# Edge stage of a graph network: straight-line chunks in an even order, 44 early chunks, block numbers loaded ahead, VectorE's work in pieces

### What is the reference?

```python
def _L3_gnn_ref(x, edge_index, We1, be1, We2, be2, Wn1, bn1, Wn2, bn2):
    src = edge_index[0]
    dst = edge_index[1]
    e_in = jnp.concatenate([x[src], x[dst]], axis=-1)
    edge_new = _mlp(e_in, We1, be1, We2, be2)      # relu(h @ W1 + b1) @ W2 + b2
    agg = jax.ops.segment_sum(edge_new, dst, num_segments=x.shape[0])
    mesh_new = _mlp(jnp.concatenate([x, agg], axis=-1), Wn1, bn1, Wn2, bn2)
    return x + mesh_new
...
x = _layernorm(x + _L2_gnn_ref(x, ...), axis=-1)
x = _layernorm(x + _L3_gnn_ref(x, edge_index, ...), axis=-1)
```

### What was edited?

All 120 chunks of the edge stage become straight-line code. Direct and early chunks alternate evenly over the whole stage (76 D, 44 E) instead of DEDEDE with a direct rest. There are 44 early chunks instead of 48, and their gathers have the same starting thresholds, counted from the end of the pass. The block numbers are copied once into 32-bit words, and each engine loads those of the next chunk (TensorE) or of this one (VectorE, which uses them a chunk later) into one of two sets of registers while other work runs. TensorE waits for VectorE's one-hots just before the sums and no longer before the q products. VectorE's gathered rows come in four pieces instead of two and its one-hots in four instead of one, each piece followed by one accumulator add.

```diff
-EARLY = 48
+EARLY = 44
 EARLY_PAIRS = EARLY // 2
 DIRECT = CHUNKS - EARLY
-TURN = "DEDEDE"
-LOOPS = EARLY // TURN.count("E")
-PER_TURN = TURN.count("D")
-SPARE = DIRECT - PER_TURN * LOOPS
-assert EARLY % 2 == 0 and LOOPS * TURN.count("E") == EARLY and SPARE >= 0 and HOT == PER_TURN
+SLOTS = HOT = 3
+ORDER = "".join("D" if (u + 1) * DIRECT // CHUNKS > u * DIRECT // CHUNKS else "E" for u in range(CHUNKS))
+AT = {kind: [u for u in range(CHUNKS) if ORDER[u] == kind] for kind in "DE"}
+DEGREES = 6
+assert EARLY % 2 == 0 and len(AT["E"]) == EARLY and CHUNKS % 2 == 0
...
+EARLY_AHEAD = EARLY + 4
...
+        block_words = rows_flat[:, CH * P:CH * P + T].bitcast(I32)
...
-        def tile_blocks(eng, c, which="block"):
-
-            if (eng, which) not in block_regs:
-                block_regs[eng, which] = [eng.alloc_register(f"{which}{u}") for u in range(CH)]
-            eng.load(block_regs[eng, which], block_of[0:1, bass.ds(CH * c, CH)])
-            return [eng.snap(r, min_val=0, max_val=NB - 1) for r in block_regs[eng, which]]
+        def load_blocks(eng, spot):
+
+            regs = block_regs.setdefault((eng, spot.par), [])
+            if not regs:
+                regs.extend(eng.alloc_register(f"block{spot.par}_{u}") for u in range(CH))
+            eng.load(regs, block_words[0:1, bass.ds(CH * spot.chunk, CH)])
+
+        def loaded_blocks(eng, spot):
+            return [eng.snap(r, min_val=0, max_val=NB - 1) for r in block_regs[eng, spot.par]]
...
+            def __init__(self, u):
+                self.u, self.par, self.hot = u, u % 2, u % HOTS
+                self.direct = ORDER[u] == "D"
+                self.k = ORDER[0:u].count(ORDER[u])
+                self.slot, self.use = self.k % SLOTS, self.k // SLOTS
                 self.chunk = EARLY + self.k if self.direct else self.k
-                self.first = self.known and not x and i == 0 and h == 0
-                self.last = x == SPARE if SPARE else self.known and i == LOOPS - 1 and h == len(TURN) - 1
+                self.group = u // DEGREES if u // DEGREES < GROUPS else None
+                self.nodes = self.group is not None and u % DEGREES == DEGREES - 1
+                self.first, self.last = u == 0, u == CHUNKS - 1
...
+        def edge_turns(body):
+
+            for u in range(CHUNKS):
+                body(Spot(u))
...
-                        pool.wait_ge(S("tile_used"), turns_before(len(MODES)) - EARLY_TURNS * (EARLY - 2 * k - u // BURST) // 2)
+                        pool.wait_ge(S("tile_used"), turns_before(len(MODES)) - EARLY_TURNS * (EARLY_AHEAD - 2 * k - u // BURST) // 2)
...
-                    pool.wait_ge(S("edge_pre"), 2 * direct_at(k - HOT) + 2)
+                    pool.wait_ge(S("edge_pre"), 2 * AT["D"][k - HOT] + 2)
...
+                freed = spot.u - 4
+                if freed >= 0 and ORDER[freed] == "E" and Spot(freed).k + SLOTS < EARLY:
+                    early(Spot(freed).k + SLOTS)
...
             def sums_of(spot):
                 h = spot.par
                 for g, tiles in groups(P):
+                    if g == 0:
+                        wait(pe, S("hot_ready"), spot.u + 1)
                     wait(pe, S("added"), CH * (spot.u - 2) + tiles[-1] + 1)
...
-                blk = tile_blocks(pe, spot.chunk)
-                if not spot.x and spot.h == 0:
-                    wait(pe, node_kept, GROUPS if spot.nodes_done else spot.i)
+                if spot.first:
+                    pe.wait_ge(S("blocks_copied"), 1)
+                    load_blocks(pe, spot)
+                blk = loaded_blocks(pe, spot)
+                if spot.u % DEGREES == 0:
+                    wait(pe, node_kept, min(spot.u // DEGREES, GROUPS))
                 wait(pe, S("hot_turned"), spot.u + 1)
-                wait(pe, S("hot_ready"), spot.u + 1)
                 for g in range(2):
                     wait(pe, S("edge_pre"), 2 * spot.u + g - 3 + 1)
...
                     last.then_inc(S("q_given"), 1)
+                if not spot.last:
+                    load_blocks(pe, spot.after())
                 if not spot.first:
...
         def edge_dve(dve):
 
-            def hots(spot):
-                nc.vector.tensor_tensor(
-                    hot_ring[spot.hot],
-                    iota_bank.unsqueeze(1).to_broadcast([P, CH, P]),
-                    local[:, bass.ds(CH * spot.chunk, CH)].unsqueeze(2).to_broadcast([P, CH, P]),
-                    ALU.is_equal).then_inc(S("hot_ready"), 1)
-
-            chain(dve)(nc.vector.tensor_copy(iota_bank, iota[:, :]))
-            hots(Spot(0, 0))
-            chain(dve)(nc.vector.memset(acc[:, :], 0.0))
-            last_of = {u: tiles[-1] for g, tiles in groups(P) for u in tiles}
-
-            def gathered(spot):
-                h = spot.par
-                for g in range(2):
+            def hots(spot, first, tiles):
+                return nc.vector.tensor_tensor(
+                    hot_ring[spot.hot][:, first:first + tiles, :],
+                    iota_bank.unsqueeze(1).to_broadcast([P, tiles, P]),
+                    local[:, bass.ds(CH * spot.chunk + first, tiles)].unsqueeze(2).to_broadcast([P, tiles, P]), ALU.is_equal)
+
+            def gathered(spot, first):
+                g, h = first // 4, spot.par
+                if first % 4 == 0:
                     wait(dve, S("q_given"), 2 * spot.u + g + 1)
                     spot.wait_rows(dve, g)
-                    nc.vector.tensor_tensor(
-                        ring_e[:, h * CH + 4 * g:h * CH + 4 * g + 4, :].rearrange("p t e -> p (t e)"), spot.q_bank(g),
-                        spot.rows()[:, 4 * g:4 * g + 4, :].rearrange("p t f -> p (t f)"), ALU.add).then_inc(S("edge_pre"), 1)
-
-            def adds_of(spot, blk):
-                for u in range(CH):
-                    if u == 0 or last_of[u] != last_of[u - 1]:
-                        wait(dve, S("summed"), CH * spot.u + last_of[u] + 1)
-                    dst = acc[:, bass.ds(blk[u] * P, P)]
-                    wait(dve, S("added"), CH * spot.u + u)
-                    nc.vector.tensor_tensor(dst, psum_sum(spot.par, u, P), dst, ALU.add).then_inc(S("added"), 1)
+                return nc.vector.tensor_tensor(
+                    ring_e[:, h * CH + first:h * CH + first + 2, :].rearrange("p t e -> p (t e)"),
+                    spot.q_bank(g)[:, first % 4 * P:(first % 4 + 2) * P],
+                    spot.rows()[:, first:first + 2, :].rearrange("p t f -> p (t f)"), ALU.add)
+
+            last_of = {u: tiles[-1] for g, tiles in groups(P) for u in tiles}
+
+            def add(spot, blk, u):
+                if u == 0 or last_of[u] != last_of[u - 1]:
+                    wait(dve, S("summed"), CH * spot.u + last_of[u] + 1)
+                dst = acc[:, bass.ds(blk[u] * P, P)]
+                wait(dve, S("added"), CH * spot.u + u)
+                nc.vector.tensor_tensor(dst, psum_sum(spot.par, u, P), dst, ALU.add).then_inc(S("added"), 1)
+
+            chain(dve)(nc.vector.tensor_copy(block_words[0:1, :], block_of[0:1, :]))
+            dve.sem_inc(S("blocks_copied"), 1)
+            chain(dve)(nc.vector.tensor_copy(iota_bank, iota[:, :]))
+            hots(Spot(0), 0, CH).then_inc(S("hot_ready"), 1)
+            chain(dve)(nc.vector.memset(acc[:, :], 0.0))
 
             def body(spot):
-                if not spot.last:
-                    hots(spot.after())
-                if not spot.first:
-                    blk = tile_blocks(dve, spot.before().chunk)
-                gathered(spot)
-                if not spot.first:
-                    adds_of(spot.before(), blk)
+                adds = [] if spot.first else [(spot.before(), loaded_blocks(dve, spot.before()))]
+                for n in range(4):
+                    rows = gathered(spot, 2 * n)
+                    if n % 2:
+                        rows.then_inc(S("edge_pre"), 1)
+                    for prev, blk in adds:
+                        add(prev, blk, n)
+                for n in range(4):
+                    if not spot.last:
+                        one = hots(spot.after(), 2 * n, 2)
+                        if n == 3:
+                            one.then_inc(S("hot_ready"), 1)
+                    if n == 2:
+                        load_blocks(dve, spot)
+                    for prev, blk in adds:
+                        add(prev, blk, 4 + n)
                 if spot.last:
-                    adds_of(spot, tile_blocks(dve, spot.chunk))
-            edge_turns(dve, body)
+                    blk = loaded_blocks(dve, spot)
+                    for u in range(CH):
+                        add(spot, blk, u)
+            edge_turns(body)
```

More of the change, by code:

```diff
@@ L451, in gnn @@
         row_ring = [big[:, NP + k * CH * P:NP + (k + 1) * CH * P].rearrange("p (t f) -> p t f", f=P) for k in range(HOT)]
-        EARLY_SLOTS = TURN.count("E")
         early_ready = [big[:, NP + (HOT + k) * CH * P:NP + (HOT + k + 1) * CH * P].rearrange("p (t f) -> p t f", f=P)
```

(68 more changed lines are left out.)

### Where does the old version spend its time?

One profiled execution on the slowest core, in us unless ns is written; L12 is line 12 of the kernel. 1 busy time (PEld: TensorE's weight loads), 2 busy tenths in 40 slices (PEclk: granted clock), 3 DMA queues, 4 the chain that ended last, 5 costly groups with the idle time before them and its releaser, 6 DMA issues. The chain is left out here.

```text
span 4744.1 us, 82758 instructions
## 1 busy us (share of the span) xinstructions
PE 3831.3 (81%) x24237; PEld 3207.3 (68%) x24238; DVE 3403.9 (72%) x7886; ACT 2336.0 (49%) x3120; POOL 2688.5 (57%) x2706
## 2 busy tenths in 40 slices
PE   5888329989889989996997997899999267776665
PEld 3665117767777768774885884899999266666654
DVE  6877989978788788877775445678887166666645
ACT  0000316655555555544555555788888145555534
POOL 3777777776057777777740000005777755555673
PEclk8998659999999999997997997899999589889877
DMA  9910029989278728853897882246777354444432
GB/s 383 373 62 3 1 63 366 367 295 320 91 247 284 248 80 284 284 159 111 295 302 173 300 297 94 67 142 202 244 235 222 105 170 152 149 152 150 139 106 68
DMA packets 364823, 923.20 MB, mean 195 GB/s; under 512 B 114026, under 2 KB 138716, under 8 KB 364531
## 3 DMA queue, kind: packets, MB, share of 16 engines
q1 hardware_dynamic: 214722, 650.09, 41.4%
q10 hardware_dynamic: 58609, 180.13, 9.9%
q0 software_dynamic: 91200, 89.42, 8.1%
HBM read 705.69 MB, written 213.71 MB: 194 GB/s over the span
## 5 line engine op out<-in xcount | busy, mean ns | idle before, releaser
L1749 POOL DMA_INDIRECT edges_halves<-local,gather_idx x832 | 864.3, 1039 | 399.5 <-issue 246.8
L1686 POOL DMA_INDIRECT adj_t<-cell_val,cell_at x832 | 815.9, 981 | 321.4 <-issue 321.4
L1138 POOL DMA_INDIRECT x_fm<-table,gather_idx x384 | 404.3, 1053 | 812.2 <-PE ps L873 695.2
L866 PE MATMUL ps<-tiles_r,stage_r 128*128 128x512 f32 x2028 | 807.9, 398 | 40.5 <-ACT tiles_r L801 32.3
L1138 POOL DMA_INDIRECT big<-table,gather_idx x576 | 549.5, 954 | 356.9 <-DVE stage L1290 195.4
L1259 PE MATMUL ps<-big,stage 128*128 x1920 | 332.8, 332 | 260.9 <-DVE onehot L1274 115.9
L801 ACT CAST tiles_r<-onehot 128x1024 fp32r<-128x1024 f16 x338 | 354.9, 1050 | 295.4 <-DMA onehot<-adj_t 163.6
L1259 PEld LDWEIGHTS ps<-big,stage 128*128 128x128 f32 x1920 | 290.0, 233 | 308.4 <-issue 308.4
L706 DVE TENSOR_SCALAR_CACHE_REDUCE big<-ps 128x512 f16<-128x512 f16 (+2 forms) x724 | 430.0, 651 | 84.2 <-PE ps L658 74.6
L873 PE MATMUL ps<-stage,big 128*128 128x130 f32 x4046 | 467.2, 277 | 18.9 <-DVE big L1027 15.3
L866 PEld LDWEIGHTS ps<-tiles_r,stage_r 128*128 128x128 f32 x2028 | 385.9, 190 | 141.0 <-issue 27.0
(11 more groups left out here) (482 smaller groups left out, 8149.9 us busy)
## 6 DMA issues: line engine op xcount, KB each, us to landing
onehot<-adj_t SPq DMA_DIRECT2D x332, 512.0 KB
big<-adj_t SPq DMA_DIRECT2D x332, 512.0 KB
onehot<-adj_s SPq DMA_DIRECT2D x170, 512.0 KB
adj_t<-rows ACTq DMA_DIRECT2D x13, 6656.0 KB
adj_s<-big ACTq DMA_DIRECT2D x157, 512.0 KB
stage<-local_rows SPq DMA_DIRECT2D x120, 512.0 KB
big<-adj_s SPq DMA_DIRECT2D x84, 512.0 KB
x_fm<-adj_s SPq DMA_DIRECT2D x84, 512.0 KB
```

The source lines that it names most:

```text
L866: nc.tensor.matmul(psum_fm(p, n)[:, 0:cut], upper_rows[:, k, :], tile[:, 0:cut], start=k == 0, stop=False, skip_group_check=True)
L1138: return nc.gpsimd.indirect_dma_start(out, None, table[0:N, :], bass.IndirectOffsetOnAxis(gather_idx[:, t:t + 1], 0))
L1686: nc.gpsimd.indirect_dma_start(out, bass.IndirectOffsetOnAxis(cells[:, c:c + 1], 0), cell_val[:, c:c + 1], None).then_inc(S(name), 16)
L1749: nc.gpsimd.indirect_dma_start(edges_halves, bass.IndirectOffsetOnAxis(slot_at[:, at:at + 1], 0), slot_val[:, at:at + 1], None).then_inc(h ...
```

### What were the times without the change?

| | |
|---|---|
| time, median of 3 runs (lowest to highest) | 4745.49 us (4744.86 to 4746.04) |
| profiled execution: time, span | 4745.87 us, 4744.1 us |
| busy over the span: PE, PEld, DVE, ACT, POOL | 3831.3, 3207.3, 3403.9, 2336.0, 2688.5 us |
| direct gathers (L1138, into big) | 576, 549.5 us busy |
| early gathers (L1138, into x_fm) | 384, 404.3 us busy |
| accumulator adds (L1300, DVE) | 960, mean 290 ns |
| adding of gathered rows (L1290, DVE, 128x512) | 240, mean 687 ns |
| granted clock of PE, 3860 to 4480 us / 4600 to 4640 us | 0.91 / 0.67 |

### Did it help?

The edit saved 3.6% of the run time.

The kernel takes 4570.4 us, against 4743.28 us before in the same runs: a ratio of 0.9635 (95% interval 0.9625 to 0.9646), 173 us less. The profiled execution has a span of 4567.2 us.

A forecast was written before the change was run, and what follows sets the result against it. GpSimd's row gathers were taken as the bound: direct gathers start near 3737, wait some 10 us, end near 4512; with the 59.8 us end, a span of about 4571, time near 4573, with a few waits 4577 us, range 4552 to 4625.

The forecast's parts named there:

- The bound: Edge stage: GpSimd's row gathers set the pace, one direct gather costing 1.258 us and a chunk of eight 10.1 us.
- a first wait of 10 us: Start of the direct gathers: with three slots full at 3767, they wait some 10 us for the first direct chunk's consumption.
- 59.8 us from the start of the last one to the end of the kernel: End of the kernel: the 59.8 us from the last gather's start to the end stay as before.
- a reserve of 4 us for further waits: Whole kernel: a few waits left raise the forecast from a time near 4573 us to 4577.
- the second gain: Start of the edge stage: four early chunks fewer, 32 gathers and two stores, shorten ScalarE's 79.47 us wait by about 42.
- VectorE's chunk at 5.9 us: VectorE in the edge stage: 5.4 us of work plus at most 0.5 us of exposed load, about 5.9 us per chunk.
- the 6.52 us it was put at: VectorE's chunk before the change: 6.52 us, of which 0.80 us is the load of eight block numbers.
- a gap of 0.80 us: VectorE's old chunk: the load of eight block numbers takes 0.80 us of its 6.52.
- VectorE stays near 6.5 us a chunk: VectorE in the edge stage: if its chunk merely stays near 6.5 us, the time is about 4610 us.
- the fetching of straight-line code: Four engines: code fetched while DMA queues carry rows, plus the pieces' fixed costs; at 7.7 us a chunk, about 4752 us.

### Why was the prediction right?

The main cause is that GpSimd no longer waits for VectorE between the row gathers of the edge stage. Its waits fell from 195.4 us (48) to 7.6 us (2), and the time fell by 173 us. They went because VectorE's chunk fell from 6.9 to 4.45 us while the gathers ask for one every 6.37 us, where before they asked every 5.03. Of the 188 us some 14 are the usual gap of 0.306 us, which each of the 46 waits that went had held; the 32 more direct gathers (40 us) and their start 41 us earlier cancel.

**The bound: right.** The prediction took a direct gather at 1.258 us, 0.952 of it busy, and let the stage end with the gathers. After the change 608 of them run from 3737.9 to 4508.9; 607 steps of 1.258 are 764 us, and the one long wait of 7.26 in place of the usual gap adds 7, together 771 us, as between the two starts. The sum expected the direct gathers to start near 3737, a first wait of 10 us, their end near 4512, and 59.8 us from the start of the last one to the end of the kernel, where 58.3 were measured. Predicted were 4577 us, measured 4570.4; the terms left over are the first wait, some 3 us too long, the end, 1.5 us too long, and a reserve of 4 us for further waits that did not come. That the number is close is no luck of sizes that cancel: VectorE's chunk, whose size was missed, does not enter the sum as long as it stays below 6.37 us.

**The earlier start as "the second gain": wrong as a cause.** The prediction counted the edge stage's start, about 42 us earlier with four early chunks fewer, as a gain beside the lost waits. Four early chunks fewer move 32 gathers from one side of the boundary to the other, and GpSimd issues 960 in either case. With 48 early chunks put back the kernel took 4573.6 us (ratio to before 0.9632, against 0.9635 with 44), and its last gather started at 4509.0, against 4508.9. ScalarE's wait of 79.47 us before the edge preparation did become 41.32, but it was not on the path once the gathers were. The sum came out right because it also added the 32 gathers to the direct ones; the prediction itself says that the total of 960 stays, which leaves nothing of a second gain.

**VectorE's chunk at 5.9 us: right in direction, mis-sized.** Measured were 4.45 us undelayed. The estimate laid the parts end to end: eight adds of 0.29 us, eight pieces near 0.39, and 0.5 us of a load. The pieces are 0.41 and the adds 0.28 us busy, but a pair of them, where neither uses the other's result, follows the last pair after 0.53 us instead of 0.69: the add starts before the piece has ended, and the next piece before the add has. One pair of the eight holds the register load and takes 0.71, so some 0.18 us of the load is exposed and not 0.5; together they make 4.45 us. Four adds in a row, each waiting for the one before, took 1.59 us before. The smaller size brought nothing to the time: with the old, unsplit sequence and the loads at their use, but 32-bit words and the even order, the chunk was 5.63 us and the kernel took 4568.7 us. The old chunk was mis-sized too: the 6.52 us it was put at stand in the straight-line code behind the loop, and in the loop, where the waits arose, a chunk took 6.9.

**What the prediction did not price: the copy to 32-bit words.** It saw a gap of 0.80 us and counted on the loads' being moved. The load itself shrank, from 1.83 us on VectorE and 1.92 on TensorE to 0.60 and 0.59. Put alone into the kernel before, with its loop, order, sequence and early chunks, the copy brought 4635.4 us, a ratio of 0.9759, which is two thirds of the whole gain, and VectorE's chunk fell from 6.9 to 5.7 us. Whether the load is shorter for the width of the numbers or for the other buffer that they lie in stays open. On the short load the Trainium skill, "DMA: Bandwidth & Descriptors", section "Latency and other measured facts", gives a floor of about 600 ns for a tensor load; the 0.59 to 0.60 us for eight words agree, and what eight halves cost it does not say.

**Two ways to the same waits.** Eight gathers, the rows of one direct chunk, take 10.06 us. Where direct and early chunks alternate, a chunk is therefore asked for every 5.03 us; evenly spread, with 76 direct of 120, every 6.37. The old chunk of 6.9 us in the loop (6.5 in straight-line code) met neither. Shortening alone was enough: with a chunk of 4.45 us, in the old order with 48 early chunks, straight-line code took 4563.5 us. Spreading alone was not quite: with 16-bit loads in straight-line code and 44 early chunks it took 4608.4 us, because 6.54 is still above 6.37. Both parts of the change act on the same waits, so their gains do not add up: spreading with straight-line code brought 3.0%, the words alone 2.4%, and both together 3.8%.

**The two ways of ending higher.** That VectorE stays near 6.5 us a chunk was given as about 4610 us, and the run in which it did, with the even order but 16-bit loads and the old sequence, took 4608.4. That the fetching of straight-line code would bring a chunk to 7.7 us did not come: with the words as the only other change the kernel took 4622.6 us as straight-line code and 4635.4 in the loop, so it costs nothing that could be seen (the intervals of the two ratios overlap). With 16-bit loads the straight-line chunk was even shorter, 6.5 us against 6.9.

### What carries over to other kernels?

Where one engine hands out work at a fixed step and bounds the stage, count its steps over the whole chain and look for its waits: here only the waits that went were a gain, and moving steps across a stage boundary was none. Compare the interval at which it asks for a chunk with the time that the other engine needs for one undelayed, before splitting that engine's work further; a longer interval by another order and a shorter chunk remove the same waits, and once the chunk is shorter than the interval, nothing more is to be had from it. Look up the length of a register load in the row of the engine's queue: the gap in front of the next instruction shows only what stands out of the work beside it. Here a copy of the numbers to 32-bit words made the load short enough to hide behind a comparison of 1.21 us, and that alone brought two thirds of the gain.

### What did the hardware show that was not expected?

- A register load of eight numbers took 1.82 to 1.86 us on VectorE's queue from 16-bit halves and 0.59 to 0.64 from 32-bit words in another buffer; on TensorE's 1.92 and 0.59 (medians).
- VectorE's two kinds of small operations, 0.41 and 0.28 us busy, followed each other in pairs every 0.53 us where neither used the other's result; four of the shorter kind, each waiting for the one before, took 1.59 us.
- The direct gathers' step of 1.258 us stayed the same in every run: a median of 952 ns busy and 0.305 to 0.307 us of gap in all eight kernels, while the changed kernel with the old order and 48 early chunks moved 216 to 220 GB/s from 3820 to 4200 us and the one before 152 to 153.
